# Second layer's attention: weight preparation and the first block's queries done inside the first layer's gate and expert stages

## The edit

The stage `l1_prepare` is gone. Its operations are cut into functions that `l0_gates` and `l0_experts` call between operations of their own: the loads behind the expert weights' loads, the sums ahead of the logits, the means and the rounding behind the gates, and the last row's factors, keys and values behind tiles 0, 1, 2 and 4 of the experts. The first block's queries, which `l1_attention` made at its start, are made in `l0_experts`: their statistics, normalisation and quantisation on VectorE behind tiles 4, 6 and 7, their products on TensorE behind tiles 9 and 11, and their transposing DMAs in SyncE's queue at tiles 7, 13 and 14. SyncE clears the spent semaphores at the start of `l1_attention`, and the first scores there wait for no query DMA. The arithmetic is the same. The long-lived buffers of the attention stage are allocated before the gate stage. Bodies that are cut short below are those of `l1_prepare`, `moments`, `normalise` and `quantise` above.

```diff
+def prepare_loads(e, c, pr):
+    for k, _ in NAMES:
+        e.dma_start(pr.w[k][:, :, :], c.d[f"l1_w{k}"]).then_inc(pr.loaded, 16)
+    e.dma_start(pr.last[:, :], c.d["ctx_last"]).then_inc(pr.loaded, 16)
+

+def prepare_sums(e, pr):
+    e.wait_ge(pr.loaded, 80)
+    for q, (k, _) in enumerate(NAMES):
+        e.tensor_reduce(pr.part[:, q:q + 1], pr.w[k][:, :, :], AX.XY, ALU.add, apply_absolute_value=True).then_inc(pr.v, 1)
+
+

+def prepare_mean(e, pr, sum_ps):
+    e.wait_ge(pr.t, 1)
+    for q, (_, o) in enumerate(NAMES):
+        e.tensor_scalar(pr.mean[:, q:q + 1], sum_ps[:, q:q + 1], 1.0 / (C * o), 1e-5, ALU.mult, ALU.max).then_inc(pr.v, 1)
+    e.wait_ge(pr.v, 8)
+    e.reciprocal(pr.inv[:, :], pr.mean[:, :]).then_inc(pr.v, 1)
+

+def prepare_weights(e, c, pr):
+    w, mean = pr.w, pr.mean
+    e.wait_ge(pr.v, 9)
+    for q, (k, _) in enumerate(NAMES):
+        e.tensor_scalar(w[k][:, :, :], w[k][:, :, :], pr.inv[:, q:q + 1], ROUND, ALU.mult, ALU.add).then_inc(pr.v, 1)
+    e.wait_ge(pr.v, 13)
...
+def prepare_factors(e, c, pr):
+    lastq, lastf, guard, rt, mean, made = pr.lastq, pr.lastf, pr.guard, pr.rt, pr.mean, pr.made
+    e.wait_ge(pr.v, 24)
+    e.wait_ge(pr.a, 3)
+    e.scalar_tensor_tensor(lastq[:, 2:3], lastq[:, 1:2], 1e-5, lastq[:, 0:1], ALU.mult, ALU.max).then_inc(made, 1)
...
+def prepare_last(e, pr, t_ps):
+    e.wait_ge(pr.t, 2)
+    e.tensor_copy(pr.last_t[:, :, :].rearrange("p j b -> p (j b)"), t_ps[:, 0:CJ * B]).then_inc(pr.made, 1)
+

+def prepare_kv(e, pr, kv_ps):
+    kv = pr.kv
+    e.wait_ge(pr.t, 3)
+    e.tensor_scalar(kv[:, 0:P], kv_ps[0:B, 0:P], pr.lastf[:, 2:3], None, ALU.mult).then_inc(pr.v, 1)
+    e.tensor_scalar(kv[:, P:2 * P], kv_ps[0:B, P:2 * P], pr.lastf[:, 3:4], None, ALU.mult).then_inc(pr.v, 1)
+    k = kv[:, 0:P].rearrange("b (a d) -> b a d", d=HD)
...
+def prepare_k_last(e, c, pr, kt_ps):
+    e.wait_ge(pr.t, 4)
+    e.tensor_copy(c.k_last[:, :, :].rearrange("p s b -> p (s b)"), kt_ps[:, 0:2 * B]).then_inc(pr.made, 1)
+

+def prepare_roots(e, c, pr):
+    e.wait_ge(pr.loaded, 80)
+    e.activation(pr.last_big[:, :], pr.last[:, :], ACT.Square, accum_out=pr.lastf[:, 0:1]).then_inc(pr.a, 1)
+    e.wait_ge(pr.a, 1)
...
+def l0_gates(nc, c, pr):
...
+            prepare_loads(e, c, pr)
...
             m.then_inc(T_("logits"), 1)
+            e.wait_ge(pr.v, 4)
+            e.matmul(sum_ps[:, 0:4], c.ones[:, :], pr.part[:, :], start=True, stop=True).then_inc(pr.t, 1)
             e.wait_ge(*V.at("gate", 0))
...
             ln_vector(e, V, A, n, c.X, 0, lambda: None)
+            prepare_sums(e, pr)
             e.wait_ge(*T_.at("logits", 0))
             e.tensor_copy(lg[:, :, :].rearrange("p k e -> p (k e)"), g_ps[:, 0:TILES * E]).then_inc(V("logits"), 1)
...
             e.tensor_tensor(gate[:, :, :], g0[:, :, :], over(both[:, :], shape, 2), ALU.mult).then_inc(V("gate"), 1)
+            prepare_mean(e, pr, sum_ps)
+            prepare_weights(e, c, pr)
...
                          ACT.Exp).then_inc(A("exp"), 1)
+            prepare_roots(e, c, pr)
             for i in range(BLOCKS):
                 e.wait_ge(*T_.at("gate_t", 0, i))
                 e.activation(c.gate_t[:, i * BT:(i + 1) * BT], t_ps[i][0:E, :], ACT.Copy).then_inc(A("gate_t"), 1)
...
+def l0_experts(nc, c, pr):
...
+        q_ps, t_ps, kt_ps = ps("q_ps"), ps("t_ps", (P, 2 * 512), BF16), ps("kt_ps", (P, 2 * 512), FP16)
+        r = Rows(sb, sem, "q")
+        junk, qn = sb("junk", [P, KT_, C]), sb("qn", [P, KT_, C])
+        q_parts = [sb(f"q_parts{x}", [P, KT_, 4, 4, 2, HD], FP16) for x in range(2)]
...
+                if t == 5:
+                    e.wait_ge(pr.v, 26)
+                    for k in range(2):
+                        e.dma_start(c.d["bounce"][k, :].rearrange("(b f) -> b f", b=B),
+                                    pr.kv[:, P + 64 * k:P + 64 * k + 64]).then_inc(pr.moved, 16)
+                if t == 7:
+                    e.wait_ge(*ints.at("done", 0))
+                    e.dma_start_transpose(r.xT[:, :, :, :].rearrange("p k j t -> p (k j) t"),
+                                          r.ints[:, :, :].rearrange("p k f -> p (k f)")).then_inc(turned, 16)
+                if t in (13, 14):
+                    x = t - 13
+                    e.wait_ge(rest if x else rounded, 2)
+                    e.dma_start_transpose(c.qT[:, x, 0:KT_, :, :].rearrange("p k c t -> p (k c) t"),
+                                          q_parts[x][:, :, :, :, :, :].rearrange("p k c h x d -> p (k c h x d)")).then_inc(sent, 16)
+            e.wait_ge(pr.moved, 32)
+            e.wait_ge(sent, 32)
             for u in range(2):
                 e.wait_ge(w_out[u], TILES // 2 * 32)
...
+                if t == 5:
+                    row_std(e, var, std, r, 0, c)
+                if t == 7:
+                    e.wait_ge(*normed.at("done", 0))
+                    row_rt(e, squares, rt, r, junk, 0, c)
+                if t == 13:
+                    e.wait_ge(*drained.at("done", 1))
+                    for dup in range(2):
+                        e.activation(copy_of(q_parts[0], dup), heads(), ACT.Copy).then_inc(rounded, 1)
...
+                if t == 13:
+                    for dup in range(2):
+                        e.wait_ge(rounded, dup + 1)
+                        e.tensor_tensor(copy_of(q_parts[1], dup), heads(), copy_of(q_parts[0], dup),
+                                        ALU.subtract).then_inc(rest, 1)
...
+                if t == 1:
+                    e.wait_ge(pr.made, 14)
+                    for j in range(CJ):
+                        m = e.transpose(t_ps[:, j * B:(j + 1) * B], pr.last_i[:, j * P:(j + 1) * P], c.identb[0:B, 0:B])
+                    m.then_inc(pr.t, 1)
+                if t == 2:
+                    e.wait_ge(pr.made, 15)
+                    for j in range(CJ):
+                        m = e.matmul(q_ps[0:B, 0:2 * P], pr.last_t[:, j, :], c.wkv[:, j, :], start=(j == 0), stop=(j == CJ - 1))
+                    m.then_inc(pr.t, 1)
+                if t == 4:
+                    e.wait_ge(pr.split, 2)
+                    for k in range(2):
+                        m = e.transpose(kt_ps[:, k * B:(k + 1) * B], pr.k_parts[:, k, :, :, :].rearrange("b k x d -> b (k x d)"),
+                                        c.identh[0:B, 0:B])
+                    m.then_inc(pr.t, 1)
+                if t in (9, 11):
+                    half = (t - 9) // 2
+                    e.wait_ge(turned, 16)
+                    e.wait_ge(pr.v, 26)
+                    e.wait_ge(*drained.at("done", half - 1))
+                    for k in (2 * half, 2 * half + 1):
+                        for j in range(CJ):
+                            m = e.matmul(q_ps[:, (k % 2) * C:(k % 2 + 1) * C], r.xT[:, k, j, :], c.wq[:, j, :],
+                                         start=(j == 0), stop=(j == CJ - 1))
+                    m.then_inc(rows_t("done"), 1)
...
+                if t == 0:
+                    prepare_factors(e, c, pr)
+                if t == 1:
+                    prepare_last(e, pr, t_ps)
+                if t == 2:
+                    prepare_kv(e, pr, q_ps)
+                if t == 4:
+                    prepare_k_last(e, c, pr, kt_ps)
+                    e.wait_ge(*V.at("bias", KT_ - 1))
+                    moments(e, own, var, r, c.X[:, 0:KT_, :])
+                if t == 6:
+                    normalise(e, own, std, normed, r, c.X[:, 0:KT_, :], 0)
+                if t == 7:
+                    e.wait_ge(*normed.at("done", 0))
+                    quantise(e, own, rt, ints, r, c.wf[:, 0:1], 0)
+                if t in (9, 11):
+                    half = (t - 9) // 2
+                    e.wait_ge(*rows_t.at("done", half))
+                    e.wait_ge(*own.now())
+                    for k in (2 * half, 2 * half + 1):
+                        e.tensor_scalar(qn[:, k, :], q_ps[:, (k % 2) * C:(k % 2 + 1) * C], r.f[:, k:k + 1], None,
+                                        ALU.mult).then_inc(*((drained("done"), 1) if k % 2 else own()))
...
 def l1_attention(nc, c):
...
 
+            clear_spent(e, spent)
             for u in range(2):
                 e.wait_ge(c.cq_kept[u], 16 * TILES // 2)
...
             fetch_last(1)
-            turn_queries(0)
             turn_keys(0)
-            for x in range(2):
-                send(0, x)
             turn_keys(2)
             for b in range(B):
...
             def score(b, h):
                 if h == 0:
-                    e.wait_ge(q_sent, 32 * (b // BB + 1))
+                    if b >= BB:
+                        e.wait_ge(q_sent, 32 * (b // BB))
                     e.wait_ge(k_in[b % DEEP // 2], (b // DEEP + 1) * 16)
...
             for b in range(LEAD):
-                project(b, 2 if b > 1 else 0)
-                if b == 1:
-                    rows(0, b)
-                    rows(1, b)
+                project(b, 0)
             score(0, 0)
             score(0, 1)
...
```

(209 more changed lines are left out.)

338 lines of the change are left out of this document (132 added, 206 removed).

## The computation

```python
def _L0_ffn_ref(hidden_states, Wg, We, be):
    ...
    probs = jax.nn.softmax(x @ Wg, axis=-1)
    top_vals, top_idx = jax.lax.top_k(probs, TOP_K)
    gates = top_vals / jnp.sum(top_vals, axis=-1, keepdims=True)
    expert_out = jnp.einsum('th,ehd->etd', x, We) + be[:, None, :]
    ...

def _L1_xattn_ref(x, y, wq, wk, wv, wo, ln_gamma, ln_beta):
    ...
    def _act_quant(x):
        scale = 127.0 / jnp.maximum(jnp.max(jnp.abs(x), axis=-1, keepdims=True), 1e-05)
        return jnp.clip(jnp.round(x * scale), -128.0, 127.0) / scale

    def _weight_quant(w):
        scale = 1.0 / jnp.maximum(jnp.mean(jnp.abs(w)), 1e-05)
        return jnp.clip(jnp.round(w * scale), -1.0, 1.0) / scale
    ...
    def bit_linear(x, w):
        xn = _rms_norm(x)
        xq = _ste(xn, _act_quant(xn))
        wq = _ste(w, _weight_quant(w))
        return jnp.einsum('bni,oi->bno', xq, wq)
    ...
    q = bit_linear(x, wq).reshape(B, N, Q_HEADS, HEAD_DIM)
    k = bit_linear(y, wk).reshape(B, S, KV_HEADS, HEAD_DIM)
    v = bit_linear(y, wv).reshape(B, S, KV_HEADS, HEAD_DIM)
    ...
x = x + _L0_ffn_ref(_layernorm(x, axis=-1), L0_ffn_Wg, L0_ffn_We, L0_ffn_be)
x = x + _L1_xattn_ref(_layernorm(x, axis=-1), ctx_1024, L1_xattn_wq, ...)
```

## The kernel as it stood

| what | us |
|---|---|
| time, median of 3 runs | 1890.26 |
| the profiled execution, its time | 1884.06 |
| the profiled execution, its span | 1882.3 |
| TensorE busy in the span | 1376.7 (73%) |
| VectorE busy | 1287.0 (68%) |
| ScalarE busy | 1005.0 (53%) |
| GpSimd busy | 768.5 (41%) |

### Profiler output for the unedited kernel

The page is one execution under the profiler, slowest core; times in us unless marked ns, Lnnn a source line. Parts: engine busy times, 40 slices in busy tenths (PEclk is TensorE's granted clock), DMA queues, the critical chain, the costliest instruction groups (busy, mean ns, idle before and its releaser), DMA issues. The chain is left out here.

```text
span 1882.3 us, 33571 instructions
## 1 busy us (share of the span) xinstructions
PE 1376.7 (73%) x12612; PEld 771.6 (41%) x12612; DVE 1287.0 (68%) x2324; ACT 1005.0 (53%) x1837; POOL 768.5 (41%) x808
## 2 busy tenths in 40 slices
PE   6997349987389347878864953444798699689898
PEld 4543125665334125555542320001344345345566
DVE  3698899932667545676766438997997897896110
ACT  1675335422244136777763343332697697687454
POOL 2364000000633034344420004665796888688443
PEclk8999669989589658887976985556799899889999
DMA  6496000000145257676722338896664475352000
GB/s 246 173 364 255 21 1 0 1 1 3 43 157 179 84 115 122 129 137 113 115 46 74 92 102 210 189 223 172 155 162 109 95 185 123 89 138 55 1 12 12
DMA packets 152100, 211.84 MB, mean 113 GB/s; under 512 B 107039, under 2 KB 112095, under 8 KB 138880
## 3 DMA queue, kind: packets, MB, share of 16 engines
q1 hardware_dynamic: 151940, 209.70, 43.0%
HBM read 154.85 MB, written 31.75 MB: 99 GB/s over the span
## 5 line engine op out<-in xcount | busy, mean ns | idle before, releaser
L2626 POOL TENSOR_TENSOR mf_st<-mf_st,mf_c_rep 128x1024 f32<-128x1024 f32 x128 | 301.8, 2358 | 284.7 <-DVE mf_st L2700 284.5
L2700 DVE TENSOR_TENSOR_SCAN mf_st<-mf_dA,mf_u_ps 128x512 f32<-128x512 f32 x256 | 310.5, 1213 | 0.0
L2528 PE MATMUL mf_y_ps<-mf_st,c_consts 128*32 128x512 f32 x512 | 142.0, 774 | 159.2 <-POOL mf_st L2626 104.2
L2570 PE MATMUL mf_eh<-mf_parts,mf_w 128*128 128x512 f16 x768 | 198.5, 397 | 26.4 <-POOL mf_parts L2649 11.8
L2811 ACT ACTIVATE mf_dA<-c_dt,c_neg_a 128x496 f32<-128x496 f32 x256 | 166.0, 701 | 90.6 <-DVE mf_st L2700 89.7
L2590 PE MATMUL mf_ey<-mf_w,mf_hid 128*128 128x256 f16 x1536 | 193.1, 277 | 0.0
L2694 DVE TENSOR_TENSOR mf_u_ps<-mf_st,mf_b_ps 128x512 f32<-128x512 f32 x256 | 177.8, 695 | 17.9 <-DMA mf_st<-xs 6.7
L2653 POOL TENSOR_TENSOR mf_hid<-mf_g,mf_hid 128x512 f16<-128x512 f32 x128 | 148.6, 1162 | 94.2 <-ACT mf_g L2828 93.8
L2590 PEld LDWEIGHTS mf_ey<-mf_w,mf_hid 128*128 128x128 f16 x1536 | 152.8, 100 | 50.6 <-issue 6.9
L2825 ACT ACTIVATE mf_hid<-mf_eh,c_vecs 128x512 f16<-128x512 f32 x128 | 88.0, 688 | 96.4 <-PE mf_eh L2570 95.9
L1243 POOL TENSOR_SCALAR mg_we<-mg_we 128x2048 f32<-128x2048 f32 x2 | 10.8, 5384 | 297.8 <-DMA mg_we<-in_l_we 297.8
(11 more groups left out here) (477 smaller groups left out, 2761.0 us busy)
## 6 DMA issues: line engine op xcount, KB each, us to landing
mf_st<-xs SPq DMA_DIRECT2D x64, 1024.0 KB, 7.2
a_ctx_t<-in_ctx_t SPq DMA_DIRECT2D x16, 1024.0 KB, 8.6
a_ctx_n<-in_ctx_n SPq DMA_DIRECT2D x16, 1024.0 KB, 8.2
cqs<-a_whole_rows SPq DMA_DIRECT2D x16, 512.0 KB, 7.1
mo_raw<-in_l_w SPq DMA_DIRECT2D x16, 512.0 KB, 3.6
ws<-mo_split SPq DMA_DIRECT2D x32, 256.0 KB, 2.3
t_cq<-cqs SPq DMA_DIRECT2D x16, 512.0 KB, 4.8
mf_w<-ws SPq DMA_DIRECT2D x32, 256.0 KB, 8.6
```

Of the source, the lines that this page charges most:

```text
L2528: m = e.matmul(y_ps[T * j:T * j + T, :], c.pick[:, gg, :], st[u % RING][:, j, :], start=(gg == 0), stop=(gg == 3))
L2570: m = e.matmul(bank("hidden", n)[:, :], w1[q][w][:, j, f * P:(f + 1) * P], parts[b % 2][x][:, j, :], start=(j == 0 and w + x == 0), stop=( ...
L2626: e.tensor_tensor(half(u, h), half(u, h), over(c_rep[u // UNITS % 2][:, :], [P, 2, BT], 1), ALU.mult).then_inc(hcs("done"), 1)
L2700: e.tensor_tensor_scan(st[u % RING][:, j, :], dA[:, n % AHEAD, :], u_ps[j % 2][:, :], 0.0, ALU.mult, ALU.add).then_inc(hs("done"), 1)
```

## Expected

The prediction took a chain through nearly empty engines to bound the kernel, with TensorE the limit in the expert stage around it. It summed 1890.3 - 33 gain + 6 cost = 1863 us, range 1854 to 1872.

## Timing with the edit

Faster: a run takes 1.3% less time than it did.

The changed kernel takes 1867.7 us (median of 4 runs, 1859.84 to 1876.24) where the kernel before took 1890.64 us beside it (1889.61 to 1893.22): ratio 0.9866, 95% interval 0.9831 to 0.9901, or 22.9 us less. The profiled execution is the shortest of the four; its span is 1858.1 us, against 1882.3 before, 24.2 us less.

The account below looks back on a forecast made before the run.

Parts of the forecast that it names:

- The gross gain: Preparation stage removed from the chain plus attention's earlier first scores: 33 us gained before the cost in the expert stage.
- The preparation's removal: Between expert stage and attention: the preparation stage leaves the chain, 21.1 us, of which 19.5 remain after semaphore clearing.
- the allowance: Head of attention: semaphore clearing moves there with more to clear, 1.5 us allowed.
- The queries: Attention's start: first scores wait for transposed keys, at 20.3 us after the stage's first load instead of 33.9; 13.5 us gained.
- The cost: Added work, mainly in the expert stage, with load queue and gate stage: 6 us.
- TensorE's inserted products: Expert stage: two query groups of 1.04 us, small transposes and last key's products, 3.5 us, all on the limiting engine.
- a standing load queue: Load queue stands still until the quantised rows are ready, which may delay the next expert weights by 1 to 2 us.
- 1 on the gate stage: Gate stage ends about 1 us later, as the weights are rounded behind the gates.
- VectorE's inserted pieces: Expert stage: pieces estimated at 15 us, cut into up to 4 us each, set against VectorE's slack.
- 26 us of slack: Expert stage: VectorE, busy 70.56 of 97 us, has 26 us of slack for the 15 us of pieces.
- four PSUM banks: Expert stage: four banks should cover VectorE's pieces of up to 4 us.
- The way to slower: Expert stage: pieces stop TensorE at some ten places for 4 us, clock falls; 40 us would make 1897 us; slower 0.03.

## Review

### Why the prediction was right, and which term was not

**What made the kernel faster.** Two chains that ran through nearly empty engines left the path. The preparation of the second layer's weights, 21.1 us between the experts and attention, vanished as a stage; and the first scores, which had waited 33.9 us from attention's first load for the first block's normalised, quantised, projected and twice transposed queries, wait 18.5 us for their keys. Each was shown alone. With only the preparation merged the kernel took 1877.71 us, 14.3 less than the 1891.99 before, and the scores again came 33.0 us after the load. With only the queries merged, and the preparation a stage of 20.6 us again, it took 1885.66 us, 6.3 less. The whole change took 1867.7 us against 1890.64, 22.9 less: the two gains add up, to the few microseconds by which runs of one kernel differ.

**The gross gain, forecast at 33 us: 35.2.** The preparation's removal was put at 21.1 us less 1.5 for semaphores cleared at attention's start; the stretch from the last addition to the first load shrank by 19.8 us, from 26.4 to 6.6, so the allowance holds at 1.3. The queries were put at 13.5 us and brought 15.4: the keys' transposing DMA was issued 14.7 us after the first load, earlier than the 15.4 of before, and the scores started 3.7 us after its issue, where the forecast had allowed the longest landing of such a DMA, 4.9.

**The cost, forecast at 6 us: 10.2 in the expert stage.** This is the term that was mis-sized. The forecast put 3.5 us on TensorE's inserted products, 1 to 2 on a standing load queue, 1 on the gate stage, and nothing on VectorE's inserted pieces. Those, some 15 us (the trace has 14.0 of busy time for them), were set against 26 us of slack, the stage's length less VectorE's busy time, and against four PSUM banks, the buffers into which TensorE can work ahead. Busy time does not give the slack. Here is VectorE in the changed kernel where it runs without a stop (timeline: bias addition, the scaling of the next tile's gates, its eight additions of the experts' results, bias addition), and two tiles of TensorE that wait for nothing:

```profile
597.51 0.42 DVE L1680 TENSOR_TENSOR c_x<-c_x,mo_b_ps 128x256 f32<-128x256 f32 x1
597.85 0.17 DVE L1669 TENSOR_SCALAR mo_g<-c_gate 128x8 f32<-128x8 f32 x1
598.05 4.33 DVE L1676 SCALAR_TENSOR_TENSOR c_x<-mo_e_ps,mo_g,c_x 128x256 f32<-128x256 f32 x8
...
602.48 0.42 DVE L1680 TENSOR_TENSOR c_x<-c_x,mo_b_ps 128x256 f32<-128x256 f32 x1
...
625.83 5.35 PE L1628 MATMUL mo_e_ps<-c_we,mo_h 128*128 128x512 f16 x24
...
631.74 5.35 PE L1628 MATMUL mo_e_ps<-c_we,mo_h 128*128 128x512 f16 x24
```

A tile takes it 4.97 us (602.48 - 597.51), as each addition reads the sum that the one before wrote: eight take 4.33 us, though one is busy 484 ns. TensorE's tile takes 5.91 (631.74 - 625.83). So VectorE wins back 0.94 us per tile at best, 8 us over the first nine tiles, and by then most of the 15 us have been inserted. It wins back less still where GpSimd, which splits the next layer's expert weights at the same time, holds up the small scaling of the gates: the 16 scalings took 8.9 us in the stage, against 3.1 before. VectorE begins its last addition for the eighth tile 3.4 us after TensorE's last product for it (588.28, after 584.16 + 0.69), where that was 0.5 us in the kernel before. The longest piece, 4.3 us, put there, makes TensorE wait at the tenth (timeline of the changed kernel):

```profile
584.16 0.69 PE L1633 MATMUL mo_b_ps<-c_small,mo_gate_t 8*128 8x256 f32 x2
...
588.28 0.42 DVE L1680 TENSOR_TENSOR c_x<-c_x,mo_b_ps 128x256 f32<-128x256 f32 x1
588.62 1.21 DVE L1251 TENSOR_REDUCE mo_amaxq<-mo_xnq 128x4 f32<-128x1024 f32 x1
...
592.27 0.69 DVE L1266 TENSOR_SCALAR mo_intsq<-mo_bigq 128x1024 bf16<-128x1024 f32 x1
592.88 0.16 DVE L1669 TENSOR_SCALAR mo_g<-c_gate 128x8 f32<-128x8 f32 x1
...
593.08 4.33 DVE L1676 SCALAR_TENSOR_TENSOR c_x<-mo_e_ps,mo_g,c_x 128x256 f32<-128x256 f32 x8
...
594.23 5.34 PE L1628 MATMUL mo_e_ps<-c_we,mo_h 128*128 128x512 f16 x24 [2.13 <-DVE c_x L1676]
```

The four PSUM banks do cover a piece of 4 us, as the forecast said, but only for a VectorE that is on time: after the piece of 4.0 us behind the first tile (541.43 to 545.41) TensorE went on to the next tile without a wait, and only the tile after that, once GpSimd had held a scaling for 1.95 us, began with a wait of 0.59. Some of the lateness reaches TensorE through ScalarE, which waits in program order for VectorE's results before it copies the next tile's rows. Moving those waits one tile later left the stage as long (all tiles but the first took 99.7 us against 98.2), and TensorE then waited for VectorE directly. All waits of TensorE's expert products in the changed kernel's stage (who waited for whom: us in total, times, longest); the 2.5 us lie ahead of the first product:

```profile
PE mo_e_ps L1628 <- ACT mo_h L1586: 4.8, 3, 2.5
PE mo_e_ps L1628 <- DVE c_x L1676: 2.7, 2, 2.1
PE mo_e_ps L1628 <- ACT mo_gate_t L1587: 1.2, 1, 1.2
```

The 10.2 us, tile by tile: 1.7 in the first tile, at a lower clock, and 8.5 in the others. Of these about 1.8 are the inserted products (put at 3.5): a group of query products lengthens a tile by 0.45 us at the full clock, where the forecast had taken 1.04 from a stretch at half of it. The remaining 6.7 are the waits (6.2 us in five places) and small gaps.

That these waits come from VectorE's lateness is shown in part by taking work from it. Of the 98.2 us that all tiles but the first took, 4.0 came back with the preparation made a stage of its own again, 3.5 with the queries put back into attention, and 2.5 with the small scaling of the gates done once for all tiles. The first two also took inserted products from TensorE, 0.9 us or so each; the third took work from VectorE alone. In the first and the third the tenth tile's products ran at a lower clock, 1.7 and 1.5 us longer, so that more than 4.0 and 2.5 us of waits and work went. How the 6.7 us divide between the inserted pieces and GpSimd's hold is not shown.

**The other terms.** The gate stage was put at 1 us more. It was 61.0 us against 61.2, but with its logit products 0.6 us faster at a higher clock; in the kernel with the gates scaled once, where they took as long as before, the stage took 62.1 us, 0.9 more. The load queue's standstill, put at 1 to 2 us, is seen (ScalarE waits 10.1 us for one tile's raw weights, TensorE 1.0 for ScalarE's next rows), but is no cost of its own: with that DMA and ScalarE's waits one tile later TensorE's wait went and the stage was no shorter.

**The sum.** 35.2 - 10.2 + 0.1 = 25.1 us; the profiled difference is 24.2, as the stretches ahead and behind, whose code is the same or nearly so, came out 3.1 us longer and 2.2 shorter. The forecast of 1863 us was 4.7 us low against the median of 1867.7, which is a cost of 4.1 us too few, less 2.2 us of gain too few, and what differs between runs of the same code. The two errors cancel in part, and so do those inside the cost, where products and load queue, put too high, paid for part of what VectorE was not charged. That much of the closeness is luck. The way to slower, waits of 4 us at ten places and the clock lost throughout, did not come: the largest wait inside the stage was 2.1 us, and the granted clock over it 0.98.

### What to carry to other kernels

To judge whether work can be slipped into a stage that another engine limits, take the period of the receiving engine's chain when it runs without a stop, not its busy time: here 0.94 us per tile were free, where busy time promised 1.6. Ask too what that engine will meet once it is late: here GpSimd's operation took 5.8 us more of it. A buffer of a few banks hides one piece, and the next only after as many tiles as the slack needs to win it back. It would follow that long pieces belong far apart, the longest cut up or put where no tile comes behind it; no run here tried that. Taking two chains that left every engine nearly idle off the path brought 35 us here, and the stage that took in their work became 10 us longer.

### What the runs showed of the hardware

- A small operation of VectorE can be held by GpSimd. The scaling of 128x8 gates takes 0.15 to 0.17 us alone; when it starts under GpSimd's subtraction it ends with it. Timeline of the changed kernel:

```profile
550.24 2.12 POOL L1609 TENSOR_TENSOR mo_split<-mo_scaled,mo_split 128x1024 f16<-128x1024 f32 x1 [1.64 <-ACT mo_split L1593]
...
550.43 1.95 DVE L1669 TENSOR_SCALAR mo_g<-c_gate 128x8 f32<-128x8 f32 x1
```

  So it was with all 32 scalings that started under a subtraction, in the five kernels that scale tile by tile: they ended 0.02 to 0.15 us after it. The 16 scalings took 3.1 us before, 8.9 with the change, and 16.4 with only the preparation merged, where the median was 1.27 us (source line of the scaling: duration in ns, shortest, median and longest):

```profile
L1616 DVE TENSOR_SCALAR mo_g<-c_gate x16: 155/1265/1914, 534.8 to 634.0; 128x8 f32<-128x8 f32 x16
```

  There VectorE, once late, met GpSimd's operation in tile after tile. Its tile then takes 4.97 - 0.17 + 1.27 = 6.07 us, and TensorE's tiles came every 6.1 us instead of 5.91 to the end of the stage, with no inserted work left. The additions that read PSUM took 482 to 487 ns throughout. The Trainium skill, page "Advanced Engine Details and Errata", section "Mode Summary", says that GpSimd's instructions and VectorE's two-port ones block each other; the trace agrees in that the scaling was blocked, with 1.95 us beside 0.17, and does not show in which mode it ran.

- TensorE's clock fell after some short waits and not after others. In the kernels with the gates scaled once, with ScalarE's roots a tile later and with only the queries merged, a wait of 1.9 to 3.6 us for VectorE at the tenth tile was followed by 24 products in 6.8 to 7.0 us instead of 5.35, at a granted clock of 0.79 in the 8 us around it, a part at 1.2 GHz and the rest at 2.4. After the changed kernel's wait of 2.13 us it stayed at 1.00, 2.4 GHz. Windows of the kernel with the gates scaled once and of the changed kernel (stretch, length, each engine's busy time, and third from the end the granted clock):

```profile
585.80:593.80 8.00, 6.07 (x22) 2.51 (x23) 7.12 (x16) 1.06 (x2) 0.00 (x0) 0.79 0.73 202
592.00:600.00 8.00, 5.87 (x27) 2.57 (x26) 7.16 (x17) 0.92 (x1) 0.00 (x0) 1.00 0.72 198
```

  Ahead of the experts' first tile TensorE was idle for 1.8 us in the kernel before, and the clock stayed at 1.00. In the changed kernel and the one with the gates scaled once it was idle for 2.5 and 2.8 us; the clock, at 1.00 during the wait, was 0.66 and 0.57 over the tile's first 4 us, and the tile took 1.7 us longer. In the other three it had stood at 0.50 (1.2 GHz) since the gate stage, so that the wait is not what lowered it, and their first tiles took 1.3 to 2.8 us longer. One run of each was profiled, and what decides it is left open.

- Runs of the same code differ by more than the terms above: the stretch ahead of the gate stage, the same code in all, took 467.1 to 473.4 us, and the one behind the first scores 1194.3 to 1204.4 us in the six, whose code there is nearly the same. Differences of a few microseconds were therefore read stage by stage, not from the medians; a stage is read from one profile of each kernel, and the clock alone moved the gate stage's logit products between 9.9 and 13.7 us.
